# A decoder layer's expert gate formed from tanh and two vector operations instead of silu and one

**Profile.** The page is one execution under the profiler, slowest core; times in us unless marked ns, Lnnn a source line. Parts: engine busy times, 40 slices in busy tenths (PEclk is TensorE's granted clock), DMA queues, the critical chain, the costliest instruction groups (busy, mean ns, idle before and its releaser), DMA issues.

```text
span 944.0 us, 19269 instructions
## 1 busy us (share of the span) xinstructions
PE 916.3 (97%) x6636; PEld 521.2 (55%) x6651; DVE 703.7 (75%) x1543; ACT 617.9 (65%) x1574; POOL 330.3 (35%) x455
## 2 busy tenths in 40 slices
PE   5999999999999999999999999999999999999995
PEld 4466666655656555655665655566544444444442
DVE  6799978787786776787666767688565468877784
ACT  4877777777776756776667675766302269988572
POOL 3577857223342313323232323221052012222222
PEclk9999999999999999999999999999999999999998
DMA  9746546677866554554625344456975998443352
GB/s 247 166 100 127 133 102 106 153 198 182 202 171 165 150 131 110 126 127 109 135 68 132 99 118 98 112 117 149 224 212 131 212 201 169 119 93 95 85 145 68
DMA packets 303680, 131.87 MB, mean 140 GB/s; under 512 B 273184, under 2 KB 277792, under 8 KB 303584
## 3 DMA queue, kind: packets, MB, share of 16 engines
q1 hardware_dynamic: 299504, 117.25, 55.4%
q0 software_dynamic: 4080, 13.39, 4.0%
HBM read 42.76 MB, written 21.51 MB: 68 GB/s over the span
## 4 chain that ended last, share of the span: by engine, by line
PE 84%; DVE 5%; ACT 2%; issue 2%; SPq 1%; POOL 1%; DMA 1%; DVEq 0%; ACTq 0%; POOLq 0%
PE S L262 7%; PE S L260 7%; PE S L261 7%; PE O L641 6%; PE O L645 6%; PE O L643 6%; PE QB L260 6%; PE QB L261 6%; PE QB L262 6%; PE OUTB L261 5%; PE OUTB L262 5%; PE OUTB L260 5%; PE S L770 4%; PE OUTB L804 4%; PE O L740 1%
## 5 line engine op out<-in xcount | busy, mean ns | idle before, releaser
L641 PE MATMUL O<-V,P 128*128 128x129 f16 x1024 | 176.5, 220 | 1.3 <-DVE P L1290 1.2
L645 PE MATMUL O<-V,P 128*128 128x129 f16 x1024 | 176.5, 220 | 0.0
L643 PE MATMUL O<-V,P 128*128 128x128 f16 x1024 | 176.4, 219 | 0.0
L1288 DVE CAST P<-P 128x1024 bf16<-128x1024 f32 x128 | 93.8, 733 | 108.1 <-ACT P L946 108.0
L1290 DVE TENSOR_TENSOR P<-P 128x1024 f16<-128x1024 f32 x128 | 160.8, 1256 | 4.4
L946 ACT ACTIVATE P<-S,cst 128x1024 f32<-128x1024 f32 x128 | 142.6, 1115 | 28.5 <-PE S L262 25.8
L1657 POOL TENSOR_SCALAR qst<-qs 128x4 f32<-128x4 f32 x64 | 14.7, 230 | 340.2 <-ACT junk L929 340.2
L929 ACT ACTIVATE junk<-QB 128x128 bf16<-128x128 f32 x208 | 54.8, 278 | 100.1 <-PE QB L262 100.0
L957 ACT ACTIVATE OTOK<-O,rd 128x128 f16<-128x128 f32 x256 | 80.9, 377 | 43.1 <-DVE rd L1295 42.6
L641 PEld LDWEIGHTS O<-V,P 128*128 128x128 bf16 x1024 | 100.3, 98 | 9.5 <-DVE P L1290 2.3
L643 PEld LDWEIGHTS O<-V,P 128*128 128x128 bf16 x1024 | 100.2, 98 | 7.2
(11 more groups left out here) (282 smaller groups left out, 1991.3 us busy)
## 6 DMA issues: line engine op xcount, KB each, us to landing
SIDE<-in_L_ffn_w_dram SPq DMA_DIRECT2D x64, 256.0 KB, 3.0
OTA<-sorted_rows SPq DMA_DIRECT2D x4, 1028.0 KB, 6.4
OTA<-in_L_attn_Wq_dram SPq DMA_DIRECT2D x4, 1024.0 KB, 7.9
SIDE<-in_L_attn_Wout_dram SPq DMA_DIRECT2D x16, 256.0 KB, 3.0
SIDE<-in_ctx_dram SPq DMA_DIRECT2D x16, 256.0 KB
ctx_split<-SIDE SPq DMA_DIRECT2D x16, 256.0 KB, 2.6
ROWB<-in_x_dram SPq DMA_DIRECT2D x16, 256.0 KB, 3.1
w_tern<-SIDE SPq DMA_DIRECT2D x32, 128.0 KB, 3.0
```

The lines of the kernel that those rows point to most:

```text
L641: nc.tensor.matmul(o, ph(g)[:, a:a + P], V[:, b % 2, j, 0:129], start=j == 0, stop=False)
L643: nc.tensor.matmul(o[:, 0:128], ph(g)[:, a:a + P], V[:, b % 2, j, 160:288], start=False, stop=False)
L645: last = nc.tensor.matmul(o, pl(g)[:, a:a + P], V[:, b % 2, j, 0:129], start=False, stop=j == NT - 1)
L1288: nc.vector.tensor_copy(ph(g)[:, cols], P32[:, cols]).then_inc(p_hi, 1)
```

**Starting point.**

| | us |
|---|---|
| time, median of 3 runs | 949.71 (947.16 to 951.41) |
| time of the profiled execution | 945.76 |
| its span, first to last instruction | 944.0 |
| TensorE matmul busy | 916.3 (97%) |
| VectorE busy | 703.7 (75%) |
| ScalarE busy | 617.9 (65%) |
| GpSimd busy | 330.3 (35%) |

**Reference program.**

```
x = x + attn(layernorm(x))
x = x + xattn(layernorm(x), ids, ctx, ctx, ctx)      # Wg = Wu = Wd = ctx
x = x + ffn(layernorm(x))

def xattn(h, ids, Wg, Wu, Wd):                       # 4 experts, F = 512
    for e in range(4):
        g = silu(einsum('bsd,fd->bsf', h, Wg[e]))
        u = einsum('bsd,fd->bsf', h, Wu[e])
        y = einsum('bsf,df->bsd', g * u, Wd[e])
        out = where(expert_ids == e, y, out)

def ffn(x, w1, w2):
    h = gelu(bitlinear(x, w1))                       # exact gelu, 8-bit inputs, ternary weights
    return bitlinear(h, w2)
```

**Change tried.** ScalarE writes t = tanh(z / 2) instead of silu(z), since silu(z) = z (1 + t) / 2. VectorE then forms (t + 1) z in place, waits for that write through a semaphore of its own, and multiplies by z and a constant. Before, VectorE formed silu(z) z and a constant in one operation. Buffers, the order of the work on each engine and all other waits stay.

```diff
-            def gated_silu(j):
+            def gated_tanh(j):
                 act.wait_ge(z_ps, j + 1)
                 if j >= 2:
                     act.wait_ge(gu, j - 1)
-                nc.scalar.activation(SIL[j % 2], O[:, (j % 2) * 512:(j % 2 + 1) * 512], ACT.Silu,
-                                     scale=1.0 / WS).then_inc(silu, 1)
+                nc.scalar.activation(SIL[j % 2], O[:, (j % 2) * 512:(j % 2 + 1) * 512], ACT.Tanh,
+                                     scale=0.5 / WS).then_inc(tanh_z, 1)
...
             def gated(j):
-                dve.wait_ge(silu, j + 1)
+                z = O[:, (j % 2) * 512:(j % 2 + 1) * 512]
+                dve.wait_ge(tanh_z, j + 1)
                 if j >= 2:
                     dve.wait_ge(gu_lo, j - 1)
-                nc.vector.scalar_tensor_tensor(GU[j % 2], O[:, (j % 2) * 512:(j % 2 + 1) * 512], GS / WS,
-                                               SIL[j % 2], ALU.mult, ALU.mult).then_inc(gu, 1)
+                nc.vector.scalar_tensor_tensor(SIL[j % 2], SIL[j % 2], 1.0, z, ALU.add, ALU.mult).then_inc(sig_z, 1)
+                dve.wait_ge(sig_z, j + 1)
+                nc.vector.scalar_tensor_tensor(GU[j % 2], z, 0.5 * GS / WS ** 2, SIL[j % 2], ALU.mult, ALU.mult
+                                               ).then_inc(gu, 1)
```

More of the change, by code:

```diff
@@ L180, in decoder_layer @@
         x_sorted = sems("x_sorted0", "x_sorted1", "x_sorted2", "x_sorted3")
-        (z_ps, silu, gu, gu_hi, gu_lo, y_ps, mask, x3) = sems(
-            "z_ps", "silu", "gu", "gu_hi", "gu_lo", "y_ps", "mask", "x3")
+        (z_ps, tanh_z, sig_z, gu, gu_hi, gu_lo, y_ps, mask, x3) = sems(
+            "z_ps", "tanh_z", "sig_z", "gu", "gu_hi", "gu_lo", "y_ps", "mask", "x3")
         gt = sems("gt0", "gt1", "gt2", "gt3")
@@ L1140, in _ @@
                 if j < PAIRS:
-                    gated_silu(j)
+                    gated_tanh(j)
                 if j <= DRAIN and tile_at(j, 10) is not None:
```

**Predicted.** The prediction took a ScalarE, VectorE and GpSimd loop to bound the filling stretch (740 to 787 us), then TensorE. Second operation 3.75 us less table load 1.28 us gave +2.5 us: 952.0 us, range 948.5 to 955.0 us.

**Outcome.**

| | before | after |
|---|---|---|
| time, median of 6 runs, us | 949.84 (947.16 to 952.61) | 955.63 (953.95 to 955.87) |
| time of the profiled execution, us | 945.76 | 953.95 |
| span, us | 944.0 | 952.2 |

The account below looks back on a forecast made before the run.

Parts of the forecast that it names:

- The cost of the second operation: Pipeline filling, first pair and some four loop turns: second VectorE operation 0.69 us plus wait 0.06 us, 5 x 0.75 = 3.75 us.
- The forecast's way to a longer time: Table loads stay and the longer gate is on the path in all ten filling iterations: 7.5 us, giving 957.2 us.
- The gain by fewer table loads: ScalarE from j = 9: if tanh shares gelu's table (0.7), some 19 loads go, but only 1.28 us comes back.
- No cost where TensorE is the limit: From 787 us on, VectorE's 1.68 us idle before the residual holds another 0.75 us, so the second operation adds nothing.

**Why the prediction missed its range.**

The forecast was 952.0 us, with a range of 948.5 to 955.0 us; its sum, +2.5 us on the first median of before, 949.71 us, gives 952.2. Six runs gave 955.63 us against 949.84, 0.66% slower.

**The main cause.** The change makes the kernel slower because a second VectorE operation, 0.69 us, stands in a loop that runs through VectorE while the pipeline fills. With silu kept and only this operation added, the stretch from the first silu to the end took 225.36 us, against 220.58 and 221.52 in two profiles of the kernel before: 4.3 us more than their mean. With the second operation left out for the first twelve pairs and kept for the last seven, the stretch of the tanh kernel took 219.69 us against 224.24 and 224.74 for the whole change, so the cost lies in the first twelve pairs. In the profile a turn of the filling loop is 7.97 us instead of 7.24.

**The cost of the second operation.** The forecast took the first pair and four turns at 0.75 us each (0.69 us and an estimated wait of 0.06), 3.75 us. The mechanism was right and the term somewhat small: it measured 4.3 us with silu (3.8 to 4.8 by either profile of before) and 4.7 us with tanh (224.49 us, the mean of the whole change, against 219.80 with one operation). The wait was shorter than estimated, as the second operation starts 0.72 us after the first (762.41, 763.13). But the chain of the changed kernel holds it eight times, not five, though the stretch grew by less than eight times 0.72 us. The forecast's way to a longer time, loads kept and the operation on the path in ten iterations, 957.2 us, did not come: silu, all its loads and two operations took 952.73 us, near the 953.5 us that the forecast's sum gave with the loads kept.

**The gain by fewer table loads.** The forecast took it as likelier than not that gelu's table also serves tanh, 19 of 20 loads gone, and only 1.28 us of them on the path. 18 loads went and ScalarE's busy time fell by 24.5 us. With tanh and only one VectorE operation, the stretch was 219.80 us, 1.25 us less than the mean of before. Beside the second operation the loads give back 0.9 us (225.36 less 224.49). So the size of the term was about right, but two profiles of the same kernel differ by up to 0.94 us, and the runs don't make so small a gain certain. The rest of the 24.5 us does not show in the time: in the changed kernel the chain runs through VectorE up to 803 us and then through TensorE, and ScalarE waits for TensorE (9.4 us, before 1.6).

The Trainium skill ("ScalarE: Activation LUTs", "Table sets: the hidden batching unit") lists tanh beside exp and beside sigmoid, and the forecast gave as the consequence that the loads would stay. The trace decides against that: tanh and gelu alternate without a load.
**No cost where TensorE is the limit.** The forecast held that VectorE's idle time of 1.68 us in each late iteration would take in the second operation. Right: hidden products start 12.09 us apart before and after, and second operations in the last seven pairs alone cost nothing (219.69 us, against 219.80 with none).

**The step that failed** is one that the sum did not write down: that everything ahead of the gate, 77% of the kernel, takes the same time in both measurements, so that a range of about 3 us either way, near the spread of three runs, would do. In the two first profiles 4.54 us of the 8.2 us between the spans had passed before the first instruction that the change touches. That part varies in one and the same program: the unchanged kernel reached its first silu at 723.42 us in one profile and at 725.58 in another, and 29 of its runs spread from 945.5 to 955.68 us. In the traces it varies in the first 25 us: over seven profiles of five programs TensorE was through with the first key and value products between 20.57 and 25.37 us, and the first silu or tanh always followed 702.54 to 702.61 us behind that.

Twelve more runs of the changed kernel gave 952.34 us against 949.22, a ratio of 1.0028 (1.0008 to 1.0047), 3.1 us, which is what the stretch says (3.44 us) and near the forecast's 2.5. That 952.34 lies so close to the forecast's 952.0 is in part luck: the sum was 0.9 us short of the stretch, and the first median of before was 0.5 us above the later one. Nor does the change itself make the start later: the median span less the stretch, an estimate of the start, is 726.1 us in these twelve runs and 726.4 us for the kernel before, but 729.4 us in the first six runs of the changed kernel. Those six, 5.8 us above those of before, therefore hold some 2.4 us (5.8 less 3.4) that the pipeline doesn't explain. Only the fastest of the six has a trace, and its start is late (727.96 us); that the others started late too is estimated and not shown. What made them late, and why their interval and the later one don't meet, stays open.

**What to carry to other kernels.**

Price an added operation by the stretch in which its engine is the loop: here it cost its full 0.7 us in each filling turn and nothing under a TensorE-bound period. A function that shares the table of its neighbour frees much of ScalarE, but 24.5 us of it were worth about 1 us, as the chain then ran through other engines: look whether the freed engine waits. And before a difference of a few us is put down to a change, mark in both profiles the first instruction that the change touches, compare only what lies behind it, and look for the rest in the start.

**What the hardware showed that was not expected.**

One load served tanh and gelu alike from the first gelu on. And the start is not fixed: over seven profiles of five programs the first silu or tanh stood between 723.10 and 727.96 us, though no operation ahead of it differs in the source. All but 0.07 us of that arises before the operation behind the first 48 key and value products. In the late start of the first profile after, TensorE had waited 2.11 us for the turned input; its granted clock then fell to the lower level, 1.2 GHz, for a while, in which it waited 1.24 us more (stretches of that profile: us, then busy time of PE, PEld, DVE, ACT, POOL, the granted clock, DMA share, GB/s):

```profile
16.00:20.00 4.00, 2.70 (x16) 1.79 (x17) 3.76 (x12) 1.57 (x3) 0.00 (x0) 0.61 1.23 201
20.00:24.00 4.00, 4.00 (x22) 2.86 (x21) 0.66 (x5) 0.63 (x4) 0.91 (x2) 0.53 0.99 315
```

The first profile before shows 1.00 in both stretches, after a wait of 0.43 us. The granted clock is not the whole account, though. The second profile of the changed kernel, whose start was nearly as late (727.36 us), shows 1.00 in both stretches, and yet 27 of its 48 products took over 0.35 us:

```profile
16.00:20.00 4.00, 2.96 (x15) 1.79 (x14) 3.66 (x15) 0.96 (x2) 0.00 (x0) 1.00 1.24 178
20.00:24.00 4.00, 4.00 (x27) 3.08 (x26) 0.14 (x2) 0.63 (x4) 0.91 (x2) 1.00 0.94 280
```

What held the turned input back is not shown. Between 8 and 12 us the DMA moved 192 to 214 GB/s in the three profiles with the earliest start and 117 to 160 GB/s in the other four.
